# A vision-transformer tower on eight cores: Haar and patch embedding channel by channel, the input queues reordered, TM's two sets of products side by side, two diagonal builds later

## The chip, the cores and the metric

The kernel runs as one program on the 8 cores of one Trainium2 chip; cores 0 to 3 are one die, 4 to 7 the other. The batch of 32 images is split over the cores, four each, and every core loads all weights; no data passes between cores. The metric is the device time of the slowest core in microseconds. The profile is one execution; its rows are those of its slowest core, core 5, where no other core is named. Engines: PE (TensorE) with its weight loader PEld, DVE (VectorE), ACT (ScalarE), POOL (GpSimd), and SP, which here only issues DMAs.

## What is computed

Two branches turn a 112x112 image with three channels into 7x7 tokens of 192 features: a 16x16 patch convolution ("loc") and four levels of a Haar wavelet packet with a 1x1 convolution behind it ("g"). Three fusion layers, a layer norm, one attention and two expert blocks follow; the change touches only the part up to the mix of the branches.

```python
loc = conv(x, pl_w, pl_b, stride=PATCH)
loc = dwconv(gelu(loc), pl_dw, pl_pw, pl_pwb)      # 3x3 depthwise, then 1x1
g = wavelet_packet(x)                              # 4 levels: 3 -> 3*256 channels
g = gelu(conv(g, pg_w1, pg_b1))
g = gelu(dwconv(g, pg_dw, pg_pw, pg_pwb))
glob = conv(g, pg_w2, pg_b2)
gate = 0.5 * (jnp.tanh(alpha) + 1.0)
h = (1.0 - gate) * loc + gate * glob
h = relu(dwconv(h, f1_dw, f1_pw, f1_pwb))
h = relu(dwconv(h, f2_dw, f2_pw, f2_pwb))
h = dwconv(loc + h, f3_dw, f3_pw, f3_pwb)          # then layer norm, attention, experts
```

## The kernel before

The order on every engine is written out by hand, and engines wait on named semaphores. What stands in one engine's program runs strictly in that order, so whatever PE waits for holds everything behind it. All matrices are float32; each `matmul` of the program is two matmul passes in the trace.

**Start.** SP issues its loads into one queue in this order: `W1K` (the weights of the 1x1 convolution behind the Haar, a part for channel 0 and one for channels 1 and 2, L349, L350), `X` (the images, two halves of three column groups, L353), `WE` from `plw` (patch convolution weights, two halves, L356), then `PW` (1x1 weights of all layers) and all later weights. ACT issues two in its own queue: first `V` (biases, depthwise weights and the gate parameter, L696), then `HAD` (the 128x128 Haar matrix, L697). PE begins with 5 filler products on zeros (`keep_clock(5, 7)`, L390, tile WARM), which write a bank that nothing reads. DVE forms sums and differences of the two halves of each channel's `W1K` (tile `SD`, L827, two operations a channel). PE multiplies them by `HAD`, one product a channel (L392 to L394), and ACT copies each result into the weight tile `WE` (L710). So the Haar transform is applied to the weights, and the images are multiplied only once.

**Embedding.** There are KC = 6 column groups of weights, two a channel. PE runs six products for `g`'s first 128 features into bank 3 (`emb_done` 1), twelve for the 64 remaining features of both branches ("mixed", loc's in the lower and g's in the upper half of the array's columns, bank 4), and six for loc's first 128 (bank 5). ACT applies Gelu to each bank: `GG`, `GM`, `GL` (L706).

**Depthwise and 1x1.** DVE does the 3x3 of `GG` into `TG` and of `GL` into `TL` (ten operations each, L834, L854, L857, `tap` counts them), with five small gate operations between (L883 to L887). PE does the 3x3 of `GM` with eight diagonal matrices (tile `DG`, built by POOL with an affine select from `V`, L1117); DVE adds the middle tap and gets `TM` (L839), whose partitions 0 to 63 are loc's and 64 to 127 g's. PE's order from there is: `TG` products, one filler, the three products of TM's g half (`g_done`), the wait for TL, TL products, the three products of TM's loc half (`loc_done`), then w2: G2A (waits for `g2_ready` 1), G2P. ACT makes `G2A` and `G2P` (Gelu, L716), `LMA`, `LMP`, `LOCA`, `LOCP` (L721, L724). DVE mixes the branches: `CURA` (L896), which needs w2 and LMA, then `CURP` (L899). From there the three fusion layers go on, each with a PE depthwise on `DG` 1, 2, 3.

**POOL** clears tiles, builds diagonal 0 once `V` is there, waits for the last `SD`, builds diagonals 1, 2, 3, clears some more (`HIDT`, `HX`, `TOK`, `KV`) and raises `pads`.

Of the kernel before, what the change touches and what calls it, by code (L numbers as in the profile page):

```python
# [21 lines left out]
KC = 2 * CIN  # L22
NLD = 2
# [58 lines left out]
def vit_tower(nc, x, plw, w1k, had, pww, vec, bcw, cst, wqk, wout, mw1, mw2, a1, a1b, a2, gw, b2r, out_main, out_cls):  # L82
    ctx = ExitStack()
    with ctx:
# [3 lines left out]
        def sem(name):  # L88
            return ctx.enter_context(nc.semaphore(name))
# [73 lines left out]
        ld_w1 = [sem(f"ld_w1_{i}") for i in range(2)]  # L163
        ld_x = [sem(f"ld_x{i}") for i in range(NLD)]
        ld_pw = [sem(f"ld_pw_{n}") for n in ("g", "loc", "f1", "f23")]
        ld_plw = [sem(f"ld_plw{i}") for i in range(NLD)]
# [213 lines left out]
        def _(pe):  # L380
# [20 lines left out]
            for k in range(KC):  # L401
                if k % (KC // NLD) == 0:
                    pe.wait_ge(ld_x[k // (KC // NLD)], 16)
                if k % 2 == 0:
                    pe.wait_ge(we_ready, k // 2 + 1)
                last = embed(0, slice(0, DA), g_columns(k, DB, D), k)
            last.then_inc(emb_done, 1)
            for k in range(KC):
                if k % (KC // NLD) == 0:
                    pe.wait_ge(ld_plw[k // (KC // NLD)], 16)  # L410
                embed(1, slice(0, DB), loc_columns(k, DA, D), k)
                last = embed(1, slice(DB, 2 * DB), g_columns(k, 0, DB), k)
            last.then_inc(emb_done, 1)
            for k in range(KC):
                last = embed(2, slice(0, DA), loc_columns(k, 0, DA), k)
            last.then_inc(emb_done, 1)
# [8 lines left out]
            def branch_from_a(layer, banks, a_in):  # L425
                wa, _ = weights(layer)
                mm(in_halves(PSUM[:, banks[0], 0:CA]), wa[:, 0:DA], padded(a_in), True, False)
                for j in range(2):
                    mm(PSUM[DB * j:DB * (j + 1), banks[1], 0:CP], wa[:, DA:D], half_of(a_in, j), True, False)

            def branch_from_b(layer, banks, half, done):
                _, wb = weights(layer)
                mm(PSUM[:, banks[0], 0:CA], wb[half, 0:DA], TM[half, :], False, True).then_inc(done, 1)
# [13 lines left out]
            branch_from_b("g", G_BANKS, slice(DB, 2 * DB), g_done)
            pe.wait_ge(ld_pw[1], 16)
            pe.wait_ge(tap, 2 * branch_taps)
            branch_from_a("loc", LOC_BANKS, TL[:, :])  # L450
            branch_from_b("loc", LOC_BANKS, slice(0, DB), loc_done)
# [26 lines left out]
            from_a("w2", W2_BANKS, G2A[:, :], None)  # L478
            pe.wait_ge(g2_ready, 2)
# [621 lines left out]
        def _(gp):  # L1101
# [24 lines left out]
            for k, f in enumerate(("f1_A", "f2_A", "f3_A")):  # L1126
                diagonal(k + 1, f)
# [9 lines left out]
            gp.sem_inc(pads, 1)  # L1137

# [134 lines left out]
```

## Time and profile before

| | us |
|---|---|
| median of 3 runs (83.52 to 90.15) | 83.68 |
| the profiled execution, its own time | 82.0 |
| its span on the slowest core (core 5) | 80.3 |
| shortest span of a core (core 0) | 76.4 |
| PE busy on core 5 | 71.1 (89%) |
| DVE, ACT, POOL busy on core 5 | 40.4, 26.7, 10.8 |
| DMA on core 5 | 11.73 MB, mean 146 GB/s |

The busy shares come from 40 equal slices of the span; a row of the timeline gives start, duration, engine, line, operation, tiles and count, and in brackets the idle time before it with what ended it. In a row of PE, `128*64` is rows by columns of the array, and the count is of passes. Of the chain of waits, the page says PE 59%, DVE 19%, DMA 8% (all of it HAD's load), ACT 8%.

### The profile page before, as it was taken

Reading aid. Unit: us, or ns where it says so; the run is one execution under the profiler, and the core shown is the slowest. Engines: PE = TensorE matmul, PEld = TensorE weight load, DVE = VectorE, ACT = ScalarE, POOL = GpSimd, SP = SyncE. Lnnn points to the kernel's source line nnn. Section 1 sums busy time; section 2 is a strip of 40 time slices with the busy share of each in tenths; the row PEclk is TensorE's granted clock in tenths of the full one; section 3 lists DMA queues with packets and bytes.
Section 4 is the critical chain, followed back from the end, with each engine's and each line's share of the span. In section 5 each row is a group of like instructions: output and inputs, shape, how many; then the busy total and the mean of one; then the engine's idle time right before and its main releaser. Section 6 shows DMA issues by size and latency. Waiting matters only on the chain.

```text
span 80.3 us, 1440 instructions; the slowest of 8 cores (76.4 to 80.3 us)
## 1 busy us (share of the span) xinstructions
PE 71.1 (89%) x546; PEld 54.2 (67%) x546; DVE 40.4 (50%) x155; ACT 26.7 (33%) x64; POOL 10.8 (13%) x36
## 2 busy tenths in 40 slices
PE   3982999999999898999999799978997999999950
PEld 3741578799557977878886765756665963798710
DVE  1073200798911957759596198945572750322030
ACT  1610420122036009020028464969228694300000
POOL 7573796000000000000000000000220000000000
PEclk9999659999999999999999999999999999999999
DMA  0989999999998899899997000000000000001100
GB/s 2 185 188 263 278 287 323 305 277 290 302 233 192 199 214 245 203 238 360 404 387 310 34 0 0 4 0 0 8 0 0 0 0 0 0 8 49 49 0 9
DMA packets 3340, 11.73 MB, mean 146 GB/s; under 512 B 621, under 2 KB 1637, under 8 KB 3109
## 3 DMA queue, kind: packets, MB, share of 16 engines
q1 hardware_dynamic: 3046, 11.53, 52.6%
q10 hardware_dynamic: 288, 0.12, 0.6%
q8 instruction: 4, 0.07, 0.3%
q14 instruction: 2, 0.02, 0.1%
HBM read 11.44 MB, written 0.22 MB: 145 GB/s over the span
## 4 chain that ended last, share of the span: by engine, by line
PE 59%; DVE 19%; DMA 8%; ACT 8%; issue 3%; ACTq 1%; DVEq 0%
PE PSUM L382 55%; DMA HAD<-had 8%; DVE ODD L830 2%; DVE TAPP L830 2%; DVE ST L921 2%; ACT P L764 2%; ACT L746 2%; PE PSUM L653 1%; DVE MX L994 1%; PE PSUM L553 1%; DVE P L997 1%; ACT KV L773 1%; PE PSUM L568 1%; DVE TL L854 1%; DVE H L1013 1%
## 5 line engine op out<-in xcount | busy, mean ns | idle before, releaser
L382 PE MATMUL PSUM<-WARM 128*128 128x256 f32 x40 | 12.3, 457 | 1.3 <-DVE WARM L822 1.3
L382 PEld LDWEIGHTS PSUM<-WARM 128*128 128x128 f32 x40 | 8.9, 233 | 3.5 <-DVE WARM L822 1.3
L382 PE MATMUL PSUM<-CURA,DG 128*128 128x144 f32 (+2 forms) x48 | 7.2, 303 | 0.6 <-ACT CURA L734 0.3
L382 PEld LDWEIGHTS PSUM<-CURA,DG 128*128 128x128 f32 x48 | 6.7, 189 | 1.1 <-issue 0.9
L1141 POOL TENSOR_TENSOR H2B<-H,BC 128x192 f32<-128x192 f32 x2 | 1.2, 588 | 44.3 <-DVE H L1013 44.3
L382 PE MATMUL PSUM<-X,WE 128*128 128x196 f32 (+1 forms) x48 | 6.8, 341 | 0.0
L382 PEld LDWEIGHTS PSUM<-X,WE 128*128 128x128 f32 (+1 forms) x48 | 6.1, 172 | 0.9 <-issue 0.5
L827 DVE TENSOR_TENSOR SD<-W1K 128x192 f32<-128x192 f32 x6 | 2.7, 504 | 4.6 <-DMA W1K<-w1k 4.6
L382 PE MATMUL PSUM<-SD,HAD 128*128 128x384 f32 x6 | 3.2, 691 | 1.9 <-DMA HAD<-had 1.9
L1117 POOL TENSOR_SCALAR_AFFINE_SELECT DG<-V 128x1024 f32<-128x1024 f32 x4 | 4.3, 1091 | 3.1 <-DVE SD L827 1.9
L382 PE MATMUL PSUM<-X2T,MW 96*128 96x180 f32 x24 | 4.2, 321 | 0.5 <-ACT X2T L807 0.5
L740 ACT ACTIVATE DEV<-MV,EPSC 128x1 f32<-128x1 f32 x6 | 1.6, 290 | 8.8 <-DVE MV L925 8.8
L382 PE MATMUL PSUM<-MW,HIDT 128*128 128x192 f32 x24 | 4.2, 326 | 0.0
L382 PEld LDWEIGHTS PSUM<-X2T,MW 96*128 96x128 f32 x24 | 3.6, 188 | 0.8 <-issue 0.8
L382 PEld LDWEIGHTS PSUM<-MW,HIDT 128*128 128x128 f32 x24 | 3.9, 190 | 0.0
L382 PE MATMUL PSUM<-A,TOK 97*32 97x384 f32 (+3 forms) x48 | 3.7, 436 | 0.0
L830 DVE SCALAR_TENSOR_TENSOR ODD<-CURP,V,ODD 128x84 f32<-128x84 f32 (+1 forms) x12 | 3.5, 295 | 0.0
L830 DVE SCALAR_TENSOR_TENSOR TAPP<-CURP,V,TAPP 128x72 f32<-128x72 f32 (+1 forms) x12 | 3.5, 288 | 0.0
L382 PEld LDWEIGHTS PSUM<-SD,HAD 128*128 128x128 f32 x6 | 1.3, 237 | 3.1 <-DMA HAD<-had 2.4
L834 DVE TENSOR_SCALAR TG<-GG,V 128x210 f32<-128x210 f32 x1 | 0.3, 331 | 5.9 <-ACT GG L706 5.9
L710 ACT ACTIVATE WE<-PSUM 128x384 f32<-128x384 f32 x3 | 1.5, 491 | 5.2 <-PE PSUM L382 5.2
L382 PE MATMUL PSUM<-A,HX 128*32 128x192 f32 x60 | 3.1, 328 | 0.0
(165 smaller groups left out, 121.6 us busy)
## 6 DMA issues: line engine op xcount, KB each, us to landing
A<-a SPq DMA_DIRECT2D x2, 2880.0 KB, 33.7
MW<-mw SPq DMA_DIRECT2D x2, 576.0 KB, 20.8
PW<-pww SPq DMA_DIRECT2D x2, 448.0 KB, 10.9
X<-x SPq DMA_DIRECT2D x2, 294.0 KB, 7.3
WE<-plw SPq DMA_DIRECT2D x2, 288.0 KB, 9.1
W1K<-w1k SPq DMA_DIRECT2D x1, 384.0 KB, 6.1
BC<-bcw SPq DMA_DIRECT2D x1, 384.0 KB, 13.2
WQK<-wqk SPq DMA_DIRECT2D x1, 288.0 KB, 13.5
```

The costliest lines, as they stand in the source:

```text
L382: return nc.tensor.matmul(out, lhsT, rhs, start=start, stop=stop)
L553: last = nc.tensor.transpose(PSUM[:, KT_BANK[n], at:at + parts], KT2[0:parts, k, NP * n + i, :, :], IDN[0:parts, 0:parts])
L568: last = nc.tensor.transpose(PSUM[:, PT_BANKS[u][a // 3], (a % 3) * 128:(a % 3 + 1) * 128], P[:, u, 2 * a:2 * a + 2, :], IDN)
L710: nc.scalar.activation(g_weights(c), PSUM[:, HAAR_BANK[c], 0:2 * D], ACT.Copy).then_inc(we_ready, 1)
L740: nc.scalar.activation(DEV[:, NU * i + u:NU * i + u + 1], MV[:, (NU * i + u) * 2 + 1:(NU * i + u + 1) * 2], ACT.Sqrt, bias=EPSC[:, :]).the ...
L746: nc.scalar.activation(DEV[:, 3 * NU + 2:3 * NU + 3], EPSC[:, :], ACT.Exp)
L764: nc.scalar.activation(at, at, ACT.Exp, scale=SCALE).then_inc(p_ready, 1)
L827: nc.vector.tensor_tensor(SD[:, c, m, :], W1K[:, c, 0, :], W1K[:, c, 1, :], op).then_inc(sd_ready, 1)
L830: nc.vector.scalar_tensor_tensor(out=out, in0=window(src, dy, dx, True), scalar=v(f, 1 + SHIFTS.index((dy, dx))), in1=out, op0=ALU.mult, o ...
L921: nc.vector.bn_stats(ST[:, (NU * i + u) * 6:(NU * i + u + 1) * 6], src).then_inc(stats[i], 1)
L1117: gp.affine_select(DG[:, k, :, :], w, [[0, NSH], [-1, 128]], ALU.is_equal, 0.0, base=0, channel_multiplier=1).then_inc(dg_ready, 1)
L1141: gp.tensor_tensor(H2B[:, tile_rows(u)], H2[:, tile_rows(u)], MB2, ALU.add).then_inc(h2b_ready, 1)
```

## The change

Everything happens ahead of CURA, and in POOL's order.

- SP's queue: W1K channel 0, X channel 0, W1K 1, X 1, W1K 2, X 2, then plw in three parts; before, W1K in two parts, X in two halves, plw in two. Each part has its own semaphore, and DVE waits for its channel's.
- ACT's queue: HAD first, then V. ACT's wait for V and the tanh stand behind the three copies to WE.
- PE: 4 fillers, Haar 0, 2 fillers, Haar 1, 1 filler, embedding of g for channel 0, Haar 2, embedding of g for channels 1 and 2, then mixed and loc in turns, channel by channel.
- PE later: no filler before TM; TM's g and loc products alternate; then G2A's products; only then the wait for TL and TL's products, which now close loc's sums; then G2P's.
- DVE: CURA waits for LMA alone, CURP for LMP.
- POOL: only diagonal 1 behind the last SD; the memsets and `pads` next; diagonal 2 waits for the end of TL's taps, diagonal 3 for `tapa_ready[0]`.

```diff
-            sp.dma_start(W1K[:, 0, :, :], w1k[:, 0, :, :]).then_inc(ld_w1[0], 16)
-            sp.dma_start(W1K[:, 1:, :, :], w1k[:, 1:, :, :]).then_inc(ld_w1[1], 16)
-            for i in range(NLD):
-                tiles = slice(KC // NLD * i, KC // NLD * (i + 1))
-                sp.dma_start(X[:, tiles, :], x[:, tiles, :]).then_inc(ld_x[i], 16)
...
+            for c in range(CIN):
+                sp.dma_start(W1K[:, c, :, :], w1k[:, c, :, :]).then_inc(ld_w1[c], 16)
+                sp.dma_start(X[:, 2 * c:2 * c + 2, :], x[:, 2 * c:2 * c + 2, :]).then_inc(ld_x[c], 16)
+            for c in range(CIN):
+                sp.dma_start(loc_weights()[:, 2 * c:2 * c + 2, :], plw[:, 2 * c:2 * c + 2, :]).then_inc(ld_plw[c], 16)
...
-            keep_clock(5, 7)
-            pe.wait_ge(ld_had, 16)
-            for c in range(CIN):
+            def haar(c):
                 pe.wait_ge(sd_ready, 2 * (c + 1))
                 mm(PSUM[:, HAAR_BANK[c], 0:2 * D], HAD[:, :], SD[:, c, :, :], True, True).then_inc(haar_done, 1)
...
+            keep_clock(4, 7)
+            pe.wait_ge(ld_had, 16)
+            haar(0)
+            keep_clock(2, 7)
+            haar(1)
             keep_clock(1, 7)
...
+            embed_g(0)
+            haar(2)
+            embed_g(1)
+            embed_g(2).then_inc(emb_done, 1)
+            embed_mixed(0)
+            embed_loc(0)
+            embed_mixed(1)
+            embed_loc(1)
+            embed_mixed(2).then_inc(emb_done, 1)
+            embed_loc(2).then_inc(emb_done, 1)
...
+                mm(PSUM[:, G_BANKS[0], 0:CA], wg[g, 0:DA], TM[g, :], False, True).then_inc(g_done, 1)
+                mm(PSUM[:, LOC_BANKS[0], 0:CA], wl[loc, 0:DA], TM[loc, :], True, False)
                 for j in range(2):
...
+                    last = mm(PSUM[DB * j:DB * (j + 1), G_BANKS[1], 0:CP], wg[g, DA:D], half_of(TM[g, :], j), False, True)
+                    mm(PSUM[DB * j:DB * (j + 1), LOC_BANKS[1], 0:CP], wl[loc, DA:D], half_of(TM[loc, :], j), True, False)
+                last.then_inc(g_done, 1)
...
-            branch_from_a("g", G_BANKS, TG[:, :])
-            keep_clock(1, 7)
+            g_from_a()
+            pe.wait_ge(ld_pw[1], 16)
             pe.wait_ge(tm_ready, 1)
...
+            both_from_b()
...
             from_a("w2", W2_BANKS, G2A[:, :], None)
+            pe.wait_ge(tap, 2 * branch_taps)
+            loc_from_a()
             pe.wait_ge(g2_ready, 2)
...
+            act.dma_start(HAD[:, :], had).then_inc(ld_had, 16)
             act.dma_start(V[:, :], vec).then_inc(ld_vec, 16)
-            act.dma_start(HAD[:, :], had).then_inc(ld_had, 16)
...
-            for k, f in enumerate(("f1_A", "f2_A", "f3_A")):
-                diagonal(k + 1, f)
+            diagonal(1, "f1_A")
...
+            gp.wait_ge(tap, 2 * branch_taps)
+            diagonal(2, "f2_A")
+            gp.wait_ge(tapa_ready[0], 1)
+            diagonal(3, "f3_A")
```

PE's order from the start to the depthwise of GM, before (a row is a run of equal products; `SD,HAD` are the Haar products, `X,WE` the embedding, with 64 partitions written where it is the mixed one):

```order
L382 MATMUL PSUM<-WARM 128x256 x5
L382 MATMUL PSUM<-SD,HAD 128x384 x3
L382 MATMUL PSUM<-WARM 128x256
L382 MATMUL PSUM<-X,WE 128x196 x6
L382 MATMUL PSUM<-X,WE 64x196 x12
L382 MATMUL PSUM<-X,WE 128x196 x6
L382 MATMUL PSUM<-GM,DG 128x196
```

The same stretch of PE's order in the changed kernel:

```order
L378 MATMUL PSUM<-WARM 128x256 x4
L378 MATMUL PSUM<-SD,HAD 128x384
L378 MATMUL PSUM<-WARM 128x256 x2
L378 MATMUL PSUM<-SD,HAD 128x384
L378 MATMUL PSUM<-WARM 128x256
L378 MATMUL PSUM<-X,WE 128x196 x2
L378 MATMUL PSUM<-SD,HAD 128x384
L378 MATMUL PSUM<-X,WE 128x196 x4
L378 MATMUL PSUM<-X,WE 64x196 x4
L378 MATMUL PSUM<-X,WE 128x196 x2
L378 MATMUL PSUM<-X,WE 64x196 x4
L378 MATMUL PSUM<-X,WE 128x196 x2
```

Haar 2 now stands behind two embedding products, and the change of the array's column split, made once and back before, is made three times.

PE's order from TG's products to w2, before:

```order
L382 MATMUL PSUM<-TG,PW 64x98 x2
L382 MATMUL PSUM<-WARM 128x256
L382 MATMUL PSUM<-TM,PW 128x196
L382 MATMUL PSUM<-TM,PW 64x98 x2
L382 MATMUL PSUM<-TL,PW 128x196
L382 MATMUL PSUM<-TL,PW 64x98 x2
L382 MATMUL PSUM<-TM,PW 128x196
L382 MATMUL PSUM<-TM,PW 64x98 x2
L382 MATMUL PSUM<-G2A,PW 128x98 x2
L382 MATMUL PSUM<-G2A,PW 64x98 x2
L382 MATMUL PSUM<-G2P,PW 128x98 x3
```

The same stretch in the changed kernel:

```order
L378 MATMUL PSUM<-TG,PW 64x98 x2
L378 MATMUL PSUM<-TM,PW 128x196 x2
L378 MATMUL PSUM<-TM,PW 64x98 x4
L378 MATMUL PSUM<-G2A,PW 128x98 x2
L378 MATMUL PSUM<-G2A,PW 64x98 x2
L378 MATMUL PSUM<-TL,PW 128x196
L378 MATMUL PSUM<-TL,PW 64x98 x2
L378 MATMUL PSUM<-G2P,PW 128x98 x3
```

TL's products moved from ahead of G2A's to behind them, TM's loc products from behind TL's to beside TM's g products, and the filler is gone.

## Rows read from the trace of the kernel before

**Rows 1.** Spans and mean granted TensorE clock of the cores, some of eight

```profile
core 0: 76.4 us, clock 1.000
...
core 2: 79.9 us, clock 0.976
...
core 5: 80.3 us, clock 0.979
...
core 7: 78.6 us, clock 0.995
```

**Rows 2.** Chain of waits, core 5: start, us, what

```profile
1.25 6.27 DMA HAD<-had
...
22.64 3.09 PE PSUM L382 x24
```

**Rows 3.** Timeline of core 5, start to the first Gelu

```profile
4.23 1.53 DVE L827 TENSOR_TENSOR SD<-W1K 128x192 f32<-128x192 f32 x2 [3.02 <-DMA W1K<-w1k]
...
4.46 1.09 POOL L1117 TENSOR_SCALAR_AFFINE_SELECT DG<-V 128x1024 f32<-128x1024 f32 x1 [1.27 <-DMA V<-vec]
...
7.36 1.16 DVE L827 TENSOR_TENSOR SD<-W1K 128x192 f32<-128x192 f32 x4 [1.60 <-DMA W1K<-w1k]
...
13.92 0.43 ACT L706 ACTIVATE GG<-PSUM,V 128x196 f32<-128x196 f32 x1 [2.62 <-PE PSUM L382]
...
18.78 0.33 DVE L834 TENSOR_SCALAR TL<-GL,V 128x210 f32<-128x210 f32 x1 [0.20 <-ACT GL L706]
...
22.11 0.38 DVE L857 TENSOR_TENSOR TL<-TL,OL 128x210 f32<-128x210 f32 x1
```

**Rows 4.** Windows of core 5, PE alone: us, busy, clock, DMA share, GB/s

```profile
5.63:7.57 1.94, 0.00 (x0) 1.00 0.87 248
7.57:8.63 1.06, 1.06 (x3) 1.00 0.95 259
8.63:12.04 3.41, 3.41 (x8) 0.50 1.01 288
```

**Rows 5.** What reads or writes X, core 5: its two DMAs, issue to landing

```profile
L353 SPq DMA_DIRECT2D X<-x x2: 422/426/429, 1.7 to 2.2; - x2
...
DMA to landing us min/median/max: 6.5/7.3/8.1
```

**Rows 6.** Timeline of core 7, Haar to CURA

```profile
7.55 2.20 PE L382 MATMUL PSUM<-SD,HAD 128*128 128x384 f32 x6 [1.65 <-DMA HAD<-had]
...
10.02 6.48 PE L382 MATMUL PSUM<-X,WE 128*128 128x196 f32 x48
12.11 1.86 PEld L382 LDWEIGHTS PSUM<-X,WE 128*64 128x64 f32 x24 [0.23 <-issue]
12.22 0.43 ACT L706 ACTIVATE GG<-PSUM,V 128x196 f32<-128x196 f32 x1 [1.93 <-PE PSUM L382]
...
14.25 1.96 PEld L382 LDWEIGHTS PSUM<-X,WE 128*128 128x128 f32 x12 [0.28 <-issue]
...
16.54 0.43 ACT L706 ACTIVATE GL<-PSUM,V 128x196 f32<-128x196 f32 x1 [1.75 <-PE PSUM L382]
...
19.25 0.70 PE L382 MATMUL PSUM<-WARM 128*128 128x256 f32 x2
...
19.88 0.91 PE L382 MATMUL PSUM<-TM,PW 64*128 64x196 f32 x6
...
20.52 0.42 ACT L716 ACTIVATE G2A<-PSUM,V 128x196 f32<-128x196 f32 x1 [3.55 <-PE PSUM L382]
...
22.59 1.00 PE L382 MATMUL PSUM<-G2A,PW 128*128 128x98 f32 x8
...
23.53 0.86 PE L382 MATMUL PSUM<-G2P,PW 64*128 64x98 f32 x6
24.04 0.42 DVE L896 SCALAR_TENSOR_TENSOR CURA<-PSUM,TH,LMA 128x196 f32<-128x196 f32 x1 [3.26 <-PE PSUM L382]
```

**Rows 7.** Timeline of core 5, the long run of fillers before the transposes

```profile
39.51 4.05 PE L382 MATMUL PSUM<-WARM 128*128 128x256 f32 x18
```

More of the change, by code:

```diff
@@ L22 @@
 KC = 2 * CIN
-NLD = 2
 DA, DB = 128, D - 128
@@ L162, in vit_tower @@
             sem("ld_" + n) for n in ("had", "vec", "cst", "bc", "qk", "wout", "mw1", "mw2", "a1", "a2", "exp"))
-        ld_w1 = [sem(f"ld_w1_{i}") for i in range(2)]
-        ld_x = [sem(f"ld_x{i}") for i in range(NLD)]
+        ld_w1 = [sem(f"ld_w1_{i}") for i in range(CIN)]
+        ld_x = [sem(f"ld_x{i}") for i in range(CIN)]
         ld_pw = [sem(f"ld_pw_{n}") for n in ("g", "loc", "f1", "f23")]
-        ld_plw = [sem(f"ld_plw{i}") for i in range(NLD)]
+        ld_plw = [sem(f"ld_plw{i}") for i in range(CIN)]
         warm, pads, kv_ones, dg_ready = sem("warm"), sem("pads"), sem("kv_ones"), sem("dg_ready")
@@ L389, in _ @@
             pe.wait_ge(warm, 1)
-            keep_clock(5, 7)
-            pe.wait_ge(ld_had, 16)
-            for c in range(CIN):
+            def haar(c):
                 pe.wait_ge(sd_ready, 2 * (c + 1))
                 mm(PSUM[:, HAAR_BANK[c], 0:2 * D], HAD[:, :], SD[:, c, :, :], True, True).then_inc(haar_done, 1)
-            keep_clock(1, 7)
             def embed(j, parts, w, k):
                 return mm(PSUM[parts, EMB_BANK[j], 0:CA], w, X[:, k, :], k == 0, k == KC - 1)
[L401 to L416, printed above, removed]
+            def embed_g(c):
+                pe.wait_ge(ld_x[c], 16)
+                pe.wait_ge(we_ready, c + 1)
+                for k in (2 * c, 2 * c + 1):
+                    last = embed(0, slice(0, DA), g_columns(k, DB, D), k)
+                return last
@@ new lines, in embed_mixed, with embed_loc @@
+            def embed_mixed(c):
+                pe.wait_ge(ld_plw[c], 16)
+                for k in (2 * c, 2 * c + 1):
+                    embed(1, slice(0, DB), loc_columns(k, DA, D), k)
+                    last = embed(1, slice(DB, 2 * DB), g_columns(k, 0, DB), k)
+                return last
+            def embed_loc(c):
+                for k in (2 * c, 2 * c + 1):
+                    last = embed(2, slice(0, DA), loc_columns(k, 0, DA), k)
+                return last
+            keep_clock(4, 7)
@@ L418, in depthwise @@
+            pe.wait_ge(ld_had, 16)
+            haar(0)
+            keep_clock(2, 7)
+            haar(1)
+            keep_clock(1, 7)
+            embed_g(0)
[8 more added lines that the diff above has]
+            embed_loc(2).then_inc(emb_done, 1)
             def depthwise(acc, src, f, done):
@@ L422, in depthwise, with g_from_a, both_from_b, loc_from_a @@
                 last.then_inc(done, 1)
-            def branch_from_a(layer, banks, a_in):
-                wa, _ = weights(layer)
-                mm(in_halves(PSUM[:, banks[0], 0:CA]), wa[:, 0:DA], padded(a_in), True, False)
+            def g_from_a():
+                wa, _ = weights("g")
+                mm(in_halves(PSUM[:, G_BANKS[0], 0:CA]), wa[:, 0:DA], padded(TG[:, :]), True, False)
                 for j in range(2):
[L429 to L433, printed above, removed]
-                for j in range(2):
-                    last = mm(PSUM[DB * j:DB * (j + 1), banks[1], 0:CP], wb[half, DA:D], half_of(TM[half, :], j), False, True)
-                last.then_inc(done, 1)
+                    mm(PSUM[DB * j:DB * (j + 1), G_BANKS[1], 0:CP], wa[:, DA:D], half_of(TG[:, :], j), True, False)
+            def both_from_b():
+                loc, g = slice(0, DB), slice(DB, 2 * DB)
+                _, wg = weights("g")
+                _, wl = weights("loc")
+                mm(PSUM[:, G_BANKS[0], 0:CA], wg[g, 0:DA], TM[g, :], False, True).then_inc(g_done, 1)
+                mm(PSUM[:, LOC_BANKS[0], 0:CA], wl[loc, 0:DA], TM[loc, :], True, False)
+                for j in range(2):
+                    last = mm(PSUM[DB * j:DB * (j + 1), G_BANKS[1], 0:CP], wg[g, DA:D], half_of(TM[g, :], j), False, True)
+                    mm(PSUM[DB * j:DB * (j + 1), LOC_BANKS[1], 0:CP], wl[loc, DA:D], half_of(TM[loc, :], j), True, False)
+                last.then_inc(g_done, 1)
+            def loc_from_a():
+                wa, _ = weights("loc")
+                mm(in_halves(PSUM[:, LOC_BANKS[0], 0:CA]), wa[:, 0:DA], padded(TL[:, :]), False, True).then_inc(loc_done, 1)
+                for j in range(2):
+                    last = mm(PSUM[DB * j:DB * (j + 1), LOC_BANKS[1], 0:CP], wa[:, DA:D], half_of(TL[:, :], j), False, True)
+                last.then_inc(loc_done, 1)
             pe.wait_ge(dg_ready, 1)
@@ L443, in _ @@
             pe.wait_ge(tap, branch_taps)
-            branch_from_a("g", G_BANKS, TG[:, :])
-            keep_clock(1, 7)
+            g_from_a()
+            pe.wait_ge(ld_pw[1], 16)
             pe.wait_ge(tm_ready, 1)
[L447 to L451, printed above, removed]
+            both_from_b()
             def from_p(layer, banks, p_in, done):
@@ L710, in _ @@
                 nc.scalar.activation(g_weights(c), PSUM[:, HAAR_BANK[c], 0:2 * D], ACT.Copy).then_inc(we_ready, 1)
+            act.wait_ge(ld_vec, 16)
+            a0 = VEC["alpha_A"][0]
+            nc.scalar.activation(TH[:, 0:2], V[:, a0:a0 + 2], ACT.Tanh).then_inc(tanh_done, 1)
             embedded(0, GG, "bias_g")
@@ L824, in _ @@
             for c in range(CIN):
-                dve.wait_ge(ld_w1[min(c, 1)], 16)
+                dve.wait_ge(ld_w1[c], 16)
                 for m, op in enumerate((ALU.add, ALU.subtract)):
@@ L894, in _ @@
             dve.wait_ge(w2_done, 1)
-            dve.wait_ge(lm_ready, 2)
+            dve.wait_ge(lm_ready, 1)
             nc.vector.scalar_tensor_tensor(out=padded(CURA[0][:, :]), in0=two_banks(W2_BANKS[0]), scalar=TH[:, 2:3], in1=in_halves(LMA[:, :]),
@@ L898, in _ @@
             dve.wait_ge(w2_done, 2)
+            dve.wait_ge(lm_ready, 2)
             nc.vector.scalar_tensor_tensor(out=CURP[0][:, :], in0=PSUM[:, W2_BANKS[1], 0:CP], scalar=TH[:, 3:4], in1=LMP[:, :],
```

6 lines of the change are left out of this document (removed).

## The prediction, made before the changed kernel ran

> **What bounds the kernel now.** I read the spans of the cores first, because the time is that of the slowest. They run from 76.4 to 80.3 us [rows 1], although all run the same program on the same shapes. The chain of waits of core 5 shows where that comes from: 6.27 us of it is HAD's load, issued second in ACT's queue, and from then on the chain is nearly all PE [rows 2]. The timeline of the start shows that the core waits for two things at once: the second part of W1K lands at 7.36 and HAD a moment later, so the first Haar product starts at about 7.57 [rows 3, 4]. PE is idle from 5.63 until then, does 1.06 us of work, and stands at half clock (0.50, that is 1.2 GHz) from 8.63 to 12.04 [rows 4]. Core 7 starts its first Haar product at 7.55, as late as core 5, but keeps the full clock; it reaches the first Gelu (GG) at 12.22 against 13.92 [rows 3, 6]. So the half clock costs 13.92 - 12.22 = 1.7 us, which is also the difference of the two spans, 80.3 and 78.6 [rows 1]. The slowest core is one with a late start that also lost its clock; core 2's mean clock, 0.976, says the same of it [rows 1].
>
> Between GG and CURA I read core 7, which shows this stretch undisturbed: 24.04 - 12.22 = 11.82 us. The chain has one solid PE block at its end, 3.09 us in 24 passes (TL's products, TM's loc products, G2A's and G2P's) [rows 2]: w2's operands are ready early (G2A's Gelu starts at 20.52), but its products stand behind loc's and start at 22.59 [rows 6].
>
> **The change, front part.** HAD goes first in its queue. V, in that place and 51 KB against HAD's 64, had landed by 4.46 [rows 3]; HAD should land at about 4.5. SD 0 takes 1.53 us today, because diagonal 0 runs from 4.46 on; the four later SD operations take 1.16, so 0.29 each [rows 3]. With V landing later the pair takes 0.58 and Haar 0 starts at about 4.9. A Haar product takes 2.20 / 3 = 0.73 us and a filler pass 4.05 / 18 = 0.225 [rows 6, 7], so with two fillers (0.9) PE is busy until about 6.5. It is then idle until SD 1.
>
> W1K 1 lands no sooner than the larger part did: ahead of and with it go 710 KB (two parts of W1K, one of X, HAD, V) against 706 KB before, so 7.4. SD 1 is done at 8.0. W1K 2 is new in its place: 1.11 MB must have gone. The two halves of X were issued at 1.7 and 2.2 and landed 6.5 and 8.1 later, at 8.2 with 1.0 MB gone and 10.3 with 1.3 MB [rows 5]; interpolated, W1K 2 lands at 8.9, SD 2 is done at 9.5, and the last X is there by 10.3. From 8.0 PE runs without a gap at full clock: Haar 1 0.73, filler 0.45, four embedding passes at 0.225 x 196 / 256 = 0.172, so 0.69, Haar 2 0.73 (starts at 9.9, after SD 2), g of channel 1 0.69, of channel 2 0.69 (its weights are copied in 0.5 behind Haar 2, under channel 1's passes). That ends at 12.0 and GG starts at 12.1: 0.1 sooner than on core 7. What the first term brings is therefore small on a late core: the Haar of channel 0 is out of the way, but W1K's end comes 1.5 us later than today. The idle gap shrinks from 1.94 us [rows 4] to 8.0 - 6.5 = 1.5, on core 7 it was 1.65 and the clock held [rows 6].
>
> **Embedding in turns.** The 48 passes of X take 6.48 us on core 7, 36 steps since the mixed ones go in pairs [rows 6]. 36 x 0.172 = 6.20, so the one change of column split and back costs 0.28. The change adds two such round trips: 0.6. The ends are nothing and twice the loader's idle times of 0.23 and 0.28, so 1.0 [rows 6]. I take 0.6, since nothing covers it: PE is the chain here. The same stretch is where a page speaks against the change: by the Trainium skill, TensorEngine Tiling (Array Packing), Key Properties, changing the tiling mode drains the array. [...]
>
> **From the last embedding to CURA**, in us behind GG. GL's Gelu starts at 16.54 - 12.22 + 0.6 = 4.9. TL's first operation comes 0.54 later (on core 5 it starts at 18.78, and GL by the same 4.32 behind GG at 18.24) and TL's last ends 3.7 after the first began [rows 3]: 9.1. The products of TG end at 19.25 - 12.22 + 0.6 = 7.6. TM's g and loc products then follow without the filler. Six passes of one half take 0.9 [rows 6]; the other half uses the other 64 rows of the array, as G2P's first products do two and two, so I take both halves as 0.9 together. If they don't overlap it is 0.9 more, and that is the bound. G2A's Gelu starts 20.52 - 19.88 = 0.64 behind TM's start, at 8.3, and is done at 8.7. G2A's products take 23.53 - 22.59 = 0.94 [rows 6]: 9.7, later than TL's 9.1, so the new wait costs nothing. TL's products, the same shapes, 0.9: 10.6. From G2P's start to CURA 24.04 - 23.53 = 0.5 [rows 6]: 11.1. Against 11.82 the gain is 0.8, of which 1.4 comes from the order and 0.6 goes to the splits. LMA (0.5) hides under the rest of TL's products and G2P's; CURP has 0.3 of CURA ahead of it for LMP.
>
> **Costed at nothing.** Three more DMA issues ahead of PW (queue-bound, and used after 18 us); tanh behind the copies, under channel 2's passes; diagonal 2, which starts when TL is done, 1.09 us [rows 3] against the 1.9 until CURA, whose DVE operation reads PSUM and one tile; diagonal 3, while DVE waits for layer 1's products. Without that cover each would hold one DVE operation by up to 1.1.
>
> **Sum.** Core 5, the slowest: 0.1 + 0.8 + 1.7 for the clock if no late core loses it = 2.6, so 82.0 of the profiled execution becomes 79.4. The runs' median is 83.68, 1.7 above that execution; I take the difference from it: **81.1**. A measurement of this kernel tells apart about 2%, that is 1.7 us.
>
> **Rivals.**
> - *The clock still falls on one late core.* A gap of 1.5 is not much below 1.65 and 1.94, rows 1 alone show three late cores (79.9, 80.3, 78.6), and the slowest one decides. Then 0.1 + 0.8 = 0.9: 82.8. For it: core 2 and core 5 both lost it [rows 1]. Against it: PE now works 1.6 us inside the old gap.
> - *Diagonal 0 holds SD 1.* V now lands behind X 0. If that is at about 7.3, the diagonal's 1.09 falls on SD 1 as it did on SD 0, where two operations took 1.53 instead of 0.58 [rows 3]: 0.9 late, a gap of 2.4, and the clock falls on every late core. -0.9 + 0.1 + 0.8 = 0, so 83.7: no change. It decides from V landing later than about 6.3. Against it: HAD went packet by packet beside the W1K part twice its neighbour's size, V goes beside X 0, half of that. By the Trainium skill, SBUF — State Buffer, Practical consequences, a VectorE instruction with two SBUF inputs contends with a GpSimd one that reads SBUF, and the first to issue blocks the other; the SD row agrees (1.53 beside diagonal 0).
> - *Slower: parts cost by the piece.* If the queue gives each part the 3.1 us that lay between the first and the second part of W1K (4.23 and 7.36 [rows 3]) whatever its size, W1K 2 lands at 4.2 + 4 x 3.1 = 16.6, GG at about 19.3, 5.4 behind today's 13.92: 83.7 + 5.4 - 0.8 = 88.3. It decides from 1.9 us a part, where W1K 2 lands at 11.8. Against it: X's larger halves landed 2.1 apart [rows 5].
> - *The products of TM don't overlap, or the splits cost their 1.0*: takes 0.4 to 0.7 from the gain, 81.5 to 81.8; inside the likeliest case's own range, 80.3 to 82.0.
>
> **How the numbers follow.** Full clock 0.46, clock lost on one core 0.30, diagonal on SD 1 0.14, parts by the piece 0.04, anything else 0.06. The range reaches from the likeliest case's low end to just above the no-change case: 80.3 to 83.9, which leaves out the slow rival and the tails. Faster by over 2% (under 82.0) is the first case and a little of the second; the rest is within 2%, but for the slow rival.
>
> **What would show it.** Right: HAD there at 4.5 and Haar 0 before 5.0 on every core; late cores' second Haar at 8.0; all mean clocks near 1.000; GG at 12.1 on the slowest core; GG to CURA 11.1; w2's G2A products ahead of TL's with no idle time at TL's. Wrong: a clock of 0.98 on some core, an SD pair of 1.5 us beside the diagonal, W1K 2 after 10, or an idle PE before TL's products.

## The result and the profile after

The changed kernel takes 80.4 us (four runs, 80.08 to 80.61) against 83.6 of the kernel before (82.75 to 83.68): ratio 0.966, 95% interval 0.955 to 0.977. The forecast was 81.1. Executions in which one die held a clock of about 0.84 over its whole span are left out of every time here; four variants had hardly any other, and for them the rows of undisturbed cores are compared instead.

The cores after, which answer to [rows 1]:

```profile
core 0: 77.8 us, clock 0.995
...
core 2: 78.0 us, clock 1.000
...
core 4: 78.3 us, clock 0.996
core 5: 78.0 us, clock 1.000
...
core 7: 77.6 us, clock 1.000
```

Core 5 went from 80.3 to 78.0 and core 2 from 79.9 to 78.0, but core 0 from 76.4 up to 77.8. In this profile there is no late core any more, and no early one either. The chain of the slowest core, 4, says why; it answers to [rows 2]:

```profile
2.66 6.84 DMA W1K<-w1k
9.53 0.64 DVE SD L848 x2
10.21 1.57 PE PSUM L378 x6
11.80 9.28 PE PSUM L378 x65
21.11 0.43 ACT G2A L737
21.59 2.66 PE PSUM L378 x20
```

HAD's 6.27 us are gone from it, and W1K's last part has taken their place with 6.84. The timeline of core 4 (start, duration, what, idle time before and what ended it), first the front, which answers to [rows 3]:

```profile
4.96 1.44 PE L378 MATMUL PSUM<-SD,HAD 128*128 128x384 f32 x2
5.57 1.09 POOL L1139 TENSOR_SCALAR_AFFINE_SELECT DG<-V 128x1024 f32<-128x1024 f32 x1 [2.38 <-DMA V<-vec]
...
7.41 0.91 PE L378 MATMUL PSUM<-SD,HAD 128*128 128x384 f32 x2
...
9.53 0.63 DVE L848 TENSOR_TENSOR SD<-W1K 128x192 f32<-128x192 f32 x2 [2.18 <-DMA W1K<-w1k]
...
10.21 0.91 PE L378 MATMUL PSUM<-SD,HAD 128*128 128x384 f32 x2 [0.80 <-DVE SD L848]
...
12.74 0.42 ACT L724 ACTIVATE GG<-PSUM,V 128x196 f32<-128x196 f32 x1 [0.99 <-PE PSUM L378]
```

and the back, which answers to [rows 6]:

```profile
17.76 0.43 ACT L724 ACTIVATE GL<-PSUM,V 128x196 f32<-128x196 f32 x1 [0.43 <-PE PSUM L378]
...
20.50 0.93 PE L378 MATMUL PSUM<-TM,PW 64*128 64x196 f32 x12
...
21.11 0.42 ACT L737 ACTIVATE G2A<-PSUM,V 128x196 f32<-128x196 f32 x1 [2.92 <-PE PSUM L378]
...
21.59 1.01 PE L378 MATMUL PSUM<-G2A,PW 128*128 128x98 f32 x8 [0.16 <-ACT G2A L737]
...
22.52 0.92 PE L378 MATMUL PSUM<-TL,PW 128*128 128x196 f32 x6
...
23.37 0.86 PE L378 MATMUL PSUM<-G2P,PW 64*128 64x98 f32 x6
...
23.88 0.42 DVE L917 SCALAR_TENSOR_TENSOR CURA<-PSUM,TH,LMA 128x196 f32<-128x196 f32 x1 [1.88 <-PE PSUM L378]
```

Front: Haar 0 starts at 4.96, Haar 1 at 7.41 with PE busy until then, and Haar 2 waits 0.80 for an SD whose W1K landed at 9.5. GG is at 12.74. Over the eight cores SD 2 starts between 8.35 (core 7) and 9.53 (core 4) and GG between 11.92 and 12.74; before, GG was between 10.13 and 13.92. In a second profiled execution of the changed kernel (80.44 us) the same wait is longer still: on core 5 SD 2 starts at 9.82, Haar 2 waits 1.23 and GG is at 13.02. Back: all twelve passes of TM in 0.93, TL's products without idle time ahead of them, and GG to CURA 23.88 - 12.74 = 11.14, against 11.82 in [rows 6]. So on the slowest core GG came 13.92 - 12.74 = 1.2 sooner and the stretch behind it got 0.7 shorter: the 1.9 between the two profiled executions.

### The profile page after: what moved, and what is told of

The parts are those of the page before. It is cut to its first block, busy times and chain, and to the rows that moved or that the text cites. A ratio compares the mean times of both kernels' runs of the same rounds, so it can differ in the third digit from the quotient of the medians.

```text
span 78.3 us, 1446 instructions; the slowest of 8 cores (77.6 to 78.3 us)
## 1 busy us (share of the span) xinstructions
PE 70.2 (90%) x546; PEld 52.4 (67%) x546; DVE 39.6 (51%) x155; ACT 26.7 (34%) x64; POOL 10.9 (14%) x36
## 2 busy tenths in 40 slices
DMA packets 3772, 11.73 MB, mean 150 GB/s; under 512 B 669, under 2 KB 2709, under 8 KB 3541
## 3 DMA queue, kind: packets, MB, share of 16 engines
q1 hardware_dynamic: 3478, 11.53, 54.5%
## 4 chain that ended last, share of the span: by engine, by line
PE 58%; DVE 17%; DMA 9%; ACT 9%; issue 3%; SPq 2%; DVEq 0%; ACTq 0%
PE PSUM L378 53%; DMA W1K<-w1k 9%; DVE ODD L851 2%; DVE TAPP L851 2%; DVE ST L943 2%; ACT P L785 2%; ACT L767 2%; PE PSUM L675 1%; DVE MX L1016 1%; PE PSUM L575 1%; SPq L350 1%; SPq L349 1%; DVE P L1019 1%; ACT KV L794 1%; PE PSUM L590 1%
## 5 line engine op out<-in xcount | busy, mean ns | idle before, releaser
L378 PE MATMUL PSUM<-WARM 128*128 128x256 f32 x40 | 11.6, 437 | 1.3 <-DVE WARM L843 1.3
L378 PE MATMUL PSUM<-X,WE 128*128 128x196 f32 (+1 forms) x48 | 7.6, 343 | 0.0
L378 PEld LDWEIGHTS PSUM<-X,WE 128*128 128x128 f32 (+1 forms) x48 | 5.4, 162 | 2.3 <-issue 1.8
L848 DVE TENSOR_TENSOR SD<-W1K 128x192 f32<-128x192 f32 x6 | 1.9, 354 | 7.1 <-DMA W1K<-w1k 7.1
L378 PE MATMUL PSUM<-XT,WQK 96*128 96x204 f32 x12 | 2.3, 342 | 0.6 <-ACT XT L771 0.6
L1007 DVE TENSOR_SCALAR BD<-KT,CST 128x204 f32<-128x204 f32 (+1 forms) x8 | 2.0, 316 | 1.7 <-ACT KT L775 1.7
```

Source lines behind the costliest of these rows:

```text
L378: return nc.tensor.matmul(out, lhsT, rhs, start=start, stop=stop)
L1007: nc.vector.tensor_scalar(BD[0:parts, h, k, :, :], KT2[0:parts, k, :, 0, 0:S], CST[0:parts, C_HEAD + h:C_HEAD + h + 1], None, ALU.mult).th ...
```

## The experiments

**HAD's place alone.**

```diff
-            act.dma_start(V[:, :], vec).then_inc(ld_vec, 16)
             act.dma_start(HAD[:, :], had).then_inc(ld_had, 16)
+            act.dma_start(V[:, :], vec).then_inc(ld_vec, 16)
```

> The kernel before with one thing changed: HAD ahead of V in ACT's queue. It tells what the late HAD alone cost. Theory of the prediction (a long gap costs the clock, the late HAD only made the start late): Haar 0 starts at 4.9 on every core, but on the late cores the large second part of W1K still lands at 7.2 to 7.4, so PE is idle from about 5.9 to 8.0 (2.1 us), the half clock comes on them as before, GG stays near 13.9, spans up to 80.3, time 83.6 like before. Rival (HAD's late landing was itself the cause of both): late cores get GG at 12.1 or sooner at full clock, slowest span 78.6, time 81.9.

Two executions took 82.84 and 82.65 us, inside the range of the kernel before (82.31 to 83.98 over all its times here). In the first, which was profiled, no core is under 78.0. The rows are of core 1 of this variant:

```profile
5.64 0.81 PE L382 MATMUL PSUM<-SD,HAD 128*128 128x384 f32 x2
...
7.59 2.06 DVE L827 TENSOR_TENSOR SD<-W1K 128x192 f32<-128x192 f32 x4 [3.20 <-DMA W1K<-w1k]
7.81 1.09 POOL L1117 TENSOR_SCALAR_AFFINE_SELECT DG<-V 128x1024 f32<-128x1024 f32 x1 [4.62 <-DMA V<-vec]
...
9.16 2.93 PE L382 MATMUL PSUM<-SD,HAD 128*128 128x384 f32 x4 [2.72 <-DVE SD L827]
```

Haar 0 is early, but V now lands where HAD did, together with W1K's large second part (5.6 to 7.6, on every core), so the diagonal falls on the four SD operations: 2.06 instead of 1.16. Haar 1 starts at 9.16, where core 5 of the kernel before had begun its first Haar product at 7.57 [rows 4], and cores 1, 3, 5 and 7 lose the clock in front of the embedding, with GG at 13.89 to 14.77. The theory's direction holds, and GG comes later than the 13.9 it said: no gain from HAD first alone can be told in the time. This is the prediction's rival on the diagonal, in the kernel where W1K's parts are large. Cores 2 and 6 (spans 80.7 and 81.0) are slow for another reason: their GG is early, at 11.31 and 11.65, but PE is idle for 0.60 ahead of TL's products, as on all four early cores, and on these two its clock falls to 0.50 soon after 22 us. So an early GG alone does not make a core quick either.

**The back part alone**, in the kernel before.

```diff
-            branch_from_a("g", G_BANKS, TG[:, :])
-            keep_clock(1, 7)
+            g_from_a()
...
+            both_from_b()
...
             from_a("w2", W2_BANKS, G2A[:, :], None)
+            pe.wait_ge(tap, 2 * branch_taps)
+            loc_from_a()
```

> The kernel before with only the back part of the change: TM's g and loc products side by side without the filler, G2A's products ahead of TL's, TL's last, CURA behind LMA alone. Theory: GG to CURA is 11.82 - 1.4 = 10.4 us on every core at full clock, and as no splits are added all of it is left: 83.6 - 1.4 = 82.2. Rival 1 (part is given back behind CURA, by CURP or by diagonals that stand where they stood): 10.4 to CURA, but under 1.0 off the time, 82.7 or more. Rival 2 (TM's halves do not overlap, 0.9 more for the two): 11.3 and 83.1.

There is no time of this variant that can be compared. Core 5 ran at clock 1.000:

```profile
10.44 0.42 ACT L716 ACTIVATE GG<-PSUM,V 128x196 f32<-128x196 f32 x1 [1.93 <-PE PSUM L382]
...
17.50 0.93 PE L382 MATMUL PSUM<-TM,PW 64*128 64x196 f32 x12
...
20.89 0.42 DVE L906 SCALAR_TENSOR_TENSOR CURA<-PSUM,TH,LMA 128x196 f32<-128x196 f32 x1 [1.88 <-PE PSUM L382]
```

20.89 - 10.44 = 10.45, and core 4 gives the same: 1.37 from the back part alone. Nothing of it is given back behind CURA (the first rival): from there to the end of the span it is 75.4 - 20.89 = 54.5 on core 5, and 78.6 - 24.04 = 54.6 on core 7 of the kernel before.

The 1.37 has parts. In [rows 6] the filler starts at 19.25, where TG's products end, and TM's products start at 19.88, 7.66 behind GG; here they start at 17.50, 7.06 behind GG. So 0.60 is the filler that is gone (TM itself was ready at 19.13 on core 7, while the filler still held PE). From TM's start to CURA 4.16 has become 3.39: the other 0.77. No run took the filler alone away.

**The embedding without turns**, in the changed kernel.

```diff
             embed_mixed(0)
-            embed_loc(0)
             embed_mixed(1)
-            embed_loc(1)
             embed_mixed(2).then_inc(emb_done, 1)
+            embed_loc(0)
+            embed_loc(1)
             embed_loc(2).then_inc(emb_done, 1)
```

> The changed kernel with the embedding back in one run per kind: all g, all mixed, all loc, so one change of the array's column split and back in place of three. Theory (the splits cost 0.28 to 0.35 each round trip, nothing covers them): GG to GL 4.3 instead of 5.0, GG to CURA 10.45 instead of 11.15, time 80.4 - 0.7 = 79.7. Rival 1 (mixed passes then wait for plw's last part, which lands near 12.5, or the turns hid something): GG to GL stays 5.0, time 80.4. Rival 2 (the 0.7 is not the splits, but shorter passes or the loader): 4.7 or more.

Core 4 of it:

```profile
11.98 0.42 ACT L724 ACTIVATE GG<-PSUM,V 128x196 f32<-128x196 f32 x1 [0.99 <-PE PSUM L378]
...
16.30 0.42 ACT L724 ACTIVATE GL<-PSUM,V 128x196 f32<-128x196 f32 x1 [1.75 <-PE PSUM L378]
...
22.42 0.42 DVE L917 SCALAR_TENSOR_TENSOR CURA<-PSUM,TH,LMA 128x196 f32<-128x196 f32 x1 [1.88 <-PE PSUM L378]
```

GG to GL is 4.32 instead of 5.02 and GG to CURA 10.44 instead of 11.14. All eight cores show the same two stretches, so the two added changes of the column split cost 0.35 each. The times, 79.23 and 80.47, lie too far apart to decide between 79.7 and 80.4. The profiled one is the 80.47, and its slowest core, 2, says why (clock 1.000, span 78.7):

```profile
5.67 1.62 PE L378 MATMUL PSUM<-SD,HAD 128*128 128x384 f32 x2 [0.63 <-DVE SD L848]
...
13.84 0.42 ACT L724 ACTIVATE GG<-PSUM,V 128x196 f32<-128x196 f32 x1 [0.99 <-PE PSUM L378]
```

Its first Haar pair takes 1.62, twice the 0.81 of a pair at full pace, and its GG is 1.9 behind core 4's. The experiment with V first takes this up.

**W1K ahead of X**, in the changed kernel, and then both.

```diff
             for c in range(CIN):
                 sp.dma_start(W1K[:, c, :, :], w1k[:, c, :, :]).then_inc(ld_w1[c], 16)
+            for c in range(CIN):
                 sp.dma_start(X[:, 2 * c:2 * c + 2, :], x[:, 2 * c:2 * c + 2, :]).then_inc(ld_x[c], 16)
```

> The changed kernel with W1K's three parts ahead of X's three in SP's queue, as the kernel before had the two. Theory (W1K's last part behind two parts of X is what sets GG on the slowest cores): SD 2 starts at 7.4 to 7.8 instead of 8.4 to 9.5, Haar 2 no longer waits, GG at 11.6 instead of 11.9 to 12.7, slowest core 1 us less, time 79.5. Rival 1 (the products of g then wait for X instead, whose last part still lands at 10.3): GG unchanged near 12.1, time 80.2 to 80.4. Rival 2 (W1K 1 and 2 compete, W1K 1 lands later, the gap before Haar 1 grows past 1.9 us and the clock falls): GG 13.5, time 82.

79.28 us (79.06 to 79.64), where the changed kernel has 80.4 and, another time, 79.91; GG is at 10.86 to 11.84, PE no longer waits for SD 2, and it never waits for X either. Core 3:

```profile
4.58 2.74 DVE L849 TENSOR_TENSOR SD<-W1K 128x192 f32<-128x192 f32 x6 [3.37 <-DMA W1K<-w1k]
...
6.66 1.03 PE L379 MATMUL PSUM<-WARM 128*128 128x256 f32 x4
...
7.52 0.81 PE L379 MATMUL PSUM<-SD,HAD 128*128 128x384 f32 x2
```

All six SD operations are done by 7.32 on this core, and now the two fillers hold Haar 1. So the order in SP's queue cost the slowest core 0.9 (GG 12.74 to 11.84) and the quickest one 1.1 (11.92 to 10.86). It is not all that the early cores paid: the quickest GG of the kernel before was 10.13.

> The changed kernel with both edits of the last two runs: W1K's three parts ahead of X's, and the embedding in one run per kind. Theory (the two gains lie in different stretches and add up): GG at 11.6 on the slowest core as in the run with W1K first, GG to CURA 10.45, time 79.3 - 0.7 = 78.6. Rival (g ends sooner, so the mixed products now catch up with plw's last part, which lands near 12.5): the gain of one run per kind shrinks, GL more than 4.4 behind GG, time 79.0 to 79.3.

There is no time of this variant that can be compared, so whether the two gains add up in it is open. In the rows they do on three cores of the first die: core 3 has GG at 11.13 and CURA at 21.58, 10.45 behind, and the spans are 76.1 to 76.3 (77.3 to 77.4 on that die with W1K first alone). The fourth, core 1, has GG at 12.69 and 77.6 us, because SD 1 waits for its W1K until 6.84, diagonal 0 falls on it at 7.07, and Haar 1 starts at 8.42: the slowest core of the die gained nothing.

> The changed kernel again, on the chip of this comparison, as the reference for the three beside it: 80.4, spans of undisturbed cores 77.0 to 78.9, GG 11.9 to 12.8, GG to CURA 11.15.

79.91 us (79.68 to 80.44), the reference for the next two.

**Without the two fillers behind Haar 0.**

```diff
             haar(0)
-            keep_clock(2, 7)
             haar(1)
```

> The changed kernel without the two filler products behind Haar 0, so that PE is idle from about 5.8 until SD 1 is done at 7.4 to 7.9, 1.6 to 2.1 us. Theory (a gap of 1.9 us cost the late cores the full clock in the kernel before, and the two fillers keep it): granted clock falls to 0.5 for some 3.4 us behind Haar 1 on the cores with the longest gaps, GG near 13.8 there, slowest span 80, time 81.9 to 82.3. Rival (the gap is not what decides, the sooner first Haar is enough): all clocks 1.000, time 80.2 to 80.4.

80.81 us (79.93 to 81.07). Windows of PE on core 6 (stretch, length, busy, clock, DMA share, GB/s):

```profile
5.50:7.66 2.16, 0.18 (x1) 1.00 0.88 227
7.66:8.90 1.24, 1.24 (x3) 0.64 0.81 268
8.90:10.95 2.05, 2.05 (x8) 0.50 1.03 309
```

After 1.98 us of idle time it stands at half clock and has GG at 13.61. The clock column of the other cores, with gaps of 0.45 to 1.54, stays at 1.00. In four executions 3 of 32 cores lose it by their mean clock (0.978), none of 72 with the fillers. So the fillers do keep the clock; they are worth 0.9 (80.81 against 79.91), less than the 1.7 of a lost clock, as not every execution loses it. The column does not show everything, though. Core 1 has a clock of 1.000, a gap of only 0.45, and this row:

```profile
7.26 1.65 PE L378 MATMUL PSUM<-SD,HAD 128*128 128x384 f32 x2 [0.45 <-DVE SD L847]
```

That pair again takes twice its 0.81, and GG is at 13.16.

**V first again**, in the changed kernel, then with six fillers instead of four.

> The changed kernel with V ahead of HAD again in ACT's queue. Theory 1 (with W1K in small parts it is W1K's last part that sets GG, so HAD's place is worth little): diagonal 0 falls on SD 0 (1.53 instead of 0.63), HAD lands at 5.3 to 6.3, Haar 0 follows, Haar 1 still at 7.5 to 8.0, GG 11.9 to 12.8 as before, time 80.4. Theory 2 (HAD first is what made the late cores quick): HAD lands at 7 on some cores, all three Haar products are late there, GG 13 or more, time 82.

81.23 us (80.96 to 81.5). Theory 1 is wrong by 1.3 us against 79.91, but not for theory 2's reason: HAD lands at 4.6 to 6.0, not 7. Core 4, timeline and windows:

```profile
6.04 1.65 PE L378 MATMUL PSUM<-SD,HAD 128*128 128x384 f32 x2 [0.99 <-DMA HAD<-had]
...
7.48 1.92 PE L378 MATMUL PSUM<-WARM 128*128 128x256 f32 x4
...
9.18 0.90 PE L378 MATMUL PSUM<-SD,HAD 128*128 128x384 f32 x2
...
11.02 0.81 PE L378 MATMUL PSUM<-SD,HAD 128*128 128x384 f32 x2
```

```profile
6.04:7.40 1.36, 1.36 (x2) 1.00 0.97 264
7.40:9.18 1.78, 1.78 (x5) 1.00 0.90 265
```

A Haar pair takes 1.65 instead of 0.81 and the four filler passes 1.92 instead of 1.03, the pace of 1.2 GHz, although the clock column says 1.00. The engine works at this pace from its first filler (the eight passes at the start take 3.78, and 1.8 at the full pace of 0.225 each), and here it kept it until about 9.2, behind an idle gap of 0.99 ahead of Haar 0. GG is at 13.44. The four cores of this die have gaps of 0.56 to 0.99 there and GG at 13.4 to 13.6; those of the other have 0.39 at most and GG at 11.6 to 12.1.

The trace of the kernel before has such a core too. It is core 1, which [rows 1] leaves out:

```profile
core 1: 80.0 us, clock 1.000
```

```profile
7.41 3.78 PE L382 MATMUL PSUM<-SD,HAD 128*128 128x384 f32 x6 [1.51 <-DMA HAD<-had]
```

Its six Haar passes take 3.78, those of core 7 2.20 [rows 6], and its GG is at 13.65. So one of the slow cores before was slow at a clock shown as full. Core 7 had the longer gap, 1.65, and kept full pace: a gap alone does not decide, and what does is open.

> The kernel with V ahead of HAD and six filler products instead of four ahead of Haar 0, so that PE has no idle time before Haar 0 even where HAD lands at 5.5 to 6. Theory (PE starts at half pace and comes to full pace only from a run without a gap; with V first, the gap of 0.6 to 1.0 ahead of Haar 0 kept four cores at half pace until 9): no core has Haar 1 at half pace, GG 11.7 to 12.8 on all, time 79.9 to 80.4 instead of 81.2. Rival (the late Haar 0 itself costs it, by the late start of everything behind): GG stays 13.4 on those cores, time 81.2 or more.

80.12 us (80.01 to 80.18), and GG at 11.73 to 12.65. Haar 0 starts at 5.75 to 6.55, no sooner than with four fillers, but without a gap ahead of it, and the Haar 1 pair takes 0.81 to 0.91 on all eight cores. So V first costs 1.3 us (81.23 against 79.91), not by the late HAD itself but by the half pace that goes on behind the gap, and two more fillers give nearly all of it back (80.12, measured another time). Whether it is the closed gap or the longer work at the start that does it, this run does not part. By the Trainium skill, TensorE: Matmul & The Clock Gate, What's actually happening, the array starts at 1.2 GHz and goes to 2.4 only after sustained work; the durations agree (3.78 for the first eight passes, 1.65 for a Haar pair behind the gap, 0.81 without it), the clock column of 1.00 does not.

**TM's halves one behind the other.**

```diff
                 mm(PSUM[:, G_BANKS[0], 0:CA], wg[g, 0:DA], TM[g, :], False, True).then_inc(g_done, 1)
-                mm(PSUM[:, LOC_BANKS[0], 0:CA], wl[loc, 0:DA], TM[loc, :], True, False)
...
                 last.then_inc(g_done, 1)
+                mm(PSUM[:, LOC_BANKS[0], 0:CA], wl[loc, 0:DA], TM[loc, :], True, False)
```

> The changed kernel with TM's two halves one behind the other: the three g products, then the three loc products, all else in the changed order. Theory (the halves overlap only when they alternate, 0.93 us for all twelve passes, and nothing hides a second 0.9): TM's products take 1.75 to 1.8, G2A's Gelu still starts 0.6 behind TM's start but its products only 1.8 behind it, GG to CURA 11.15 + 0.7 = 11.85, time 79.9 + 0.7 = 80.6. Rival (PE waits for G2A's Gelu anyway, and order alone gives the gain): GG to CURA 11.15 to 11.3, time 79.9 to 80.1.

Core 3:

```profile
19.34 1.73 PE L378 MATMUL PSUM<-TM,PW 64*128 64x196 f32 x12
19.96 0.42 ACT L738 ACTIVATE G2A<-PSUM,V 128x196 f32<-128x196 f32 x1 [2.92 <-PE PSUM L378]
...
21.01 1.01 PE L378 MATMUL PSUM<-G2A,PW 128*128 128x98 f32 x8
```

1.73 against 0.93 for the same passes, and GG to CURA 11.72 on every core: 0.58 more, a little under the 0.7 expected, since PE had waited 0.16 for G2A anyway. Time 80.56 (80.28 to 81.0). So the 1.37 of the back part falls into 0.60 for the filler, 0.58 for alternating, and 0.2 for what is left, G2A's products ahead of TL's.

**Diagonals 2 and 3 back behind diagonal 1.**

```diff
-            diagonal(1, "f1_A")
+            for k, f in enumerate(("f1_A", "f2_A", "f3_A")):
+                diagonal(k + 1, f)
```

> The changed kernel with diagonals 2 and 3 back right behind diagonal 1. Theory (their place is worth nothing here): the three run from about 9.6 to 12.9, DVE's first operation of TG starts at 12.6 to 13, so at most one operation is held, under 0.3; GG to CURA 11.15 to 11.3, time 79.9 to 80.1. Rival (diagonals beside TG's operations hold DVE as diagonal 0 does SD): TG's ten operations end 0.9 later, so do TM and CURA, time 80.8.

80.2 us (80.01 to 80.86), not told apart from the changed kernel, but the stretch shows a price. Core 0:

```profile
9.43 3.18 POOL L1139 TENSOR_SCALAR_AFFINE_SELECT DG<-V 128x1024 f32<-128x1024 f32 x3 [2.00 <-DVE SD L848]
...
12.48 1.73 DVE L855 TENSOR_SCALAR TG<-GG,V 128x210 f32<-128x210 f32 x1 [3.11 <-ACT GG L724]
...
13.02 0.90 POOL L1152 MEMSET HX<- 128x960 f32 x1
...
20.11 0.93 PE L378 MATMUL PSUM<-TM,PW 64*128 64x196 f32 x12 [0.36 <-DVE TM L860]
```

TG's first operation takes 1.73 instead of 0.33, beside the memsets that the diagonals push back: on core 6 it starts at 12.48, when the last diagonal has ended at 12.36, and still takes 1.46. PE waits 0.36 for TM, and GG to CURA is 11.29 (core 6) to 11.55 (core 0). Neither theory had this: the place is worth up to 0.4. By the Trainium skill, SBUF — State Buffer, SBUF: two separate sides, a VectorE operation in a two-port mode and a GpSimd one exclude each other for a whole instruction. The row agrees: the operation is 1.4 us longer and ends with the last of the memsets (14.2).

**W1K ahead of X, with five fillers and one.**

```diff
-            keep_clock(4, 7)
+            keep_clock(5, 7)
             pe.wait_ge(ld_had, 16)
             haar(0)
-            keep_clock(2, 7)
+            keep_clock(1, 7)
```

with W1K ahead of X as above.

> A candidate: the changed kernel with W1K's parts ahead of X's, five filler products ahead of Haar 0 and one behind it (four and two before). Theory (with W1K 1 landing at 5 to 7, the second filler product behind Haar 0 only delays Haar 1 by 0.43, and the fifth ahead covers the gap before Haar 0): GG 11.2 to 11.6, slowest span 77.0, time 78.9 against 79.3. Rival (on cores where W1K 1 lands at 7 the gap before Haar 1 passes 1.9 us and the clock falls there): one core of eight or more at clock 0.98, time 80.5 or more. Second rival (five products at half pace delay Haar 0 by 0.4 where it could start at 4.84, and what one end gives the other takes): 79.3.

79.06 us (78.95 to 79.22), ratio to the kernel before 0.958 (0.954 to 0.962), spans 76.6 to 77.4, GG at 10.98 to 11.79. All its five times lie under all nine of the changed kernel (79.68 to 80.61), but these were measured at other times, and the distance, 1.1 to 1.7%, is under the 2% that can be told apart. Against W1K first with four and two fillers (79.28) the 0.2 is not told apart either.

## Why the prediction was right or wrong

- *The slowest core is a late one that lost its clock, and the change takes both away.* Right for cores 5 and 2, and incomplete. GG's spread of 3.8 us became 0.8 (1.6 in the second profile), and no mean clock is under 0.994. But the profile had a fourth late core, core 1 with 80.0 us, 0.3 under the slowest, at a clock of 1.000: it ran its Haar products at half pace, which no term of the prediction covers. That the changed kernel has hardly any such core was not foreseen, and it is not excluded there: the run without turns, whose front is the changed kernel's, has one with GG at 13.84.
- *HAD at 4.5, Haar 0 before 5.0.* HAD landed at 3.8 to 4.8 (0.81 and the 3.0 to 4.0 to landing), Haar 0 starts at 4.84 to 5.39, past 5.0 on four of the eight cores. What ends last there is often SD 0 or the fillers at half pace.
- *The gap of 1.5 ahead of Haar 1.* Missed in the good direction: none on core 4, 1.12 at most. I priced Haar 0 at 0.73 and a filler at 0.225, the full pace; at the start they take up to twice that (Haar 0's pair 1.44 on core 4).
- *W1K 2 lands at 8.9, GG at 12.1: 0.1 gained.* The term of the front was mis-sized for the slowest core. It landed at 9.5 on core 4, Haar 2 waited, GG came at 12.74: 0.5 lost against core 7's 12.22. The prediction read late cores alone and did not say that the early ones pay for X ahead of W1K.
- *1.4 from the order, TM's halves in 0.9, no wait at TL.* Right in the sum: 1.37, 0.93, no idle time. The name is wrong: 0.60 of it is the filler that no longer stands ahead of TM, 0.58 the alternating, and the order of G2A and TL 0.2.
- *0.6 for two splits.* 0.70, 0.35 each where the prediction read 0.28.
- *The diagonals' new place at nothing.* Right in the sum, wrong in the reason. Against the kernel before it costs nothing. But with W1K 2 late, POOL's old order would have held TG and cost up to 0.4; the later place saves this, which I left out, and the cover that I named was not the one that counts.
- *The rivals.* No core lost the clock. The diagonal did fall on SD 1 on core 0 (1.07 instead of 0.63), but with V there by 6.1 it cost no more than that; where W1K's parts are large it is real (the first experiment). The parts did not cost by the piece.
- *The sum, 2.6.* Between the profiled executions 1.9 (1.2 of the front and clock where I had 1.8, 0.7 of the back where I had 0.8). Between medians 3.2. The difference is my last step: I took 2.6 from a median that lay 1.7 above its profile as if that distance stayed, and for the changed kernel it is 0.3. So 81.1 is near 80.4 because two errors of opposite sign met, 0.7 too much and 1.3 too little. Why the medians moved further than the profiles is shown in part. In the 23 dies of the kernel before beside the experiments that kept the clock above 0.95, the slowest core has 79.9 to 82.3 us, and nine of them hold a core at 81.5 to 81.8 with a mean clock of 1.000; in 18 of the changed kernel the slowest has 77.4 to 78.9. Cores at half pace and a clock of 1.000 are in the traces (80.0 us before, 78.4 with the back part alone, 78.7 without turns); none of 81.5 was caught in one, so that these are the same is likely and not shown.

## What to carry to other kernels

When the slowest core decides, read every core's front before pricing a change to the loads: a new queue order can give to the late cores what it takes from the early ones. What all later products need (here the weights of all channels) goes ahead of what is needed one channel at a time, even where the work is in turns. And a filler's worth is read at the gap that it closes: two here closed the gap that cost the clock, two more at the start gave back 1.1 us where V came first, and the one ahead of TM, where there was no gap, cost 0.60. Read the durations of equal products beside the clock column: a core can run at half pace while the column says 1.00.

## What the runs showed of the hardware

- At its start PE runs at half pace while the granted clock is shown as 1.00 (0.47 us a filler pass instead of 0.225). With V first, behind a gap of 0.56 to 0.99 us, it went on so until about 9, which is 1.5 us at GG. In the kernel before it went on so behind a gap of 1.51 on core 1 and not behind one of 1.65 on core 7. Nothing but the durations shows it.
- A small load in a second queue lands together with the large part that the first queue has under way: HAD before (5.2 to 7.6, that part 5.0 to 7.4), V in the variant with HAD first (5.8 to 7.8, that part 5.6 to 7.6); with parts half as large V was there by 6.1 on every core of the changed kernel, and at 7.0 on one core of the variant with W1K first and no turns.
- The same twelve passes on two halves of the array's rows take 0.93 alternating and 1.73 one half after the other.
- A float32 operation with one input, TENSOR_SCALAR on TG, takes 1.73 us instead of 0.33 beside POOL's memsets, which read nothing.
- One change of the array's column split and back costs 0.35 us in a run of 128x196 float32 products (GG to GL 5.02 with three, 4.32 with one).
